# An attention stage over gathered rows: source rows copied one chunk later in ScalarE's order, logits apart from values in PSUM, bias in PSUM

**Profiler page.** One profiled execution on the slowest core, in us unless ns is written; L12 is line 12 of the kernel. 1 busy time (PEld: TensorE's weight loads), 2 busy tenths in 40 slices (PEclk: granted clock), 3 DMA queues, 4 the chain that ended last, 5 costly groups with the idle time before them and its releaser, 6 DMA issues.

```text
span 3191.8 us, 42482 instructions
## 1 busy us (share of the span) xinstructions
PE 1689.9 (53%) x10241; PEld 1442.9 (45%) x10241; DVE 1948.2 (61%) x3695; ACT 1180.3 (37%) x2741; POOL 2379.9 (75%) x2458
## 2 busy tenths in 40 slices
PE   3666665766666466666566566657676662000000
PEld 2555564656656455555355555535555542000000
DVE  6877785888888654545345444436887776633430
ACT  2666665455445433333232333315555441100000
POOL 6777777777777377777757777757777777777777
PEclk9999997555555677777677777758988885555555
DMA  4777674444444466566465565538787764221210
GB/s 140 227 219 215 206 227 130 148 153 143 157 153 133 172 210 200 192 207 201 141 215 194 196 214 194 190 110 274 261 268 257 251 206 159 93 74 66 78 55 19
DMA packets 291965, 554.23 MB, mean 174 GB/s; under 512 B 65759, under 2 KB 74205, under 8 KB 291838
## 3 DMA queue, kind: packets, MB, share of 16 engines
q1 hardware_dynamic: 216254, 478.05, 43.0%
q0 software_dynamic: 75584, 74.78, 10.8%
HBM read 309.38 MB, written 245.87 MB: 174 GB/s over the span
## 4 chain that ended last, share of the span: by engine, by line
POOL 43%; issue 15%; DMA 6%; DVE 2%; PE 1%; POOLq 1%; ACT 0%; SPq 0%; DVEq 0%; ACTq 0%
POOL GX L633 32%; POOL out_rows L677 10%; DMA GX<-tab_dram,ix 6%; POOL ix L595 0%; POOL G L633 0%; POOLq L677 0%; PE ps L901 0%; DVE B L1609 0%; PE ps L896 0%; DVE SS L1611 0%; DMA tab_dram<-yrow,seam_i 0%; PE ps L891 0%; DVE PR L1619 0%; DMA G<-in_x,ix 0%; DVE SS L1481 0%
## 5 line engine op out<-in xcount | busy, mean ns | idle before, releaser
L633 POOL DMA_INDIRECT GX<-tab_dram,ix x1176 | 1183.6, 1006 | 354.1 <-issue 340.0
L633 POOL DMA_INDIRECT G<-in_x,ix x392 | 396.6, 1012 | 117.9 <-issue 116.8
L677 POOL DMA_INDIRECT out_rows<-G,ix x392 | 385.8, 984 | 118.5 <-issue 117.9
L633 POOL DMA_INDIRECT GX<-in_x,ix x392 | 380.3, 970 | 118.1 <-issue 115.7
L755 PE MATMUL ps<-ident,G 128*128 128x128 f32 x1564 | 266.0, 298 | 49.1 <-DMA G<-tab_dram 30.6
L1607 DVE COPY B<-SS 128x64 f32<-128x64 f32 x84 | 19.9, 237 | 414.2 <-DMA GX<-tab_dram,ix 414.1
L1133 ACT ACTIVATE rows_sb<-DH 128x512 f32<-128x512 f32 x196 | 122.1, 623 | 343.9 <-DVE DH L1565 343.9
L755 PEld LDWEIGHTS ps<-ident,G 128*128 128x128 f32 x1564 | 200.6, 154 | 57.0 <-issue 51.9
L1565 DVE TENSOR_TENSOR DH<-ps,b_bc 128x512 f32<-128x512 f32 x196 | 130.3, 686 | 150.8 <-PE ps L934 150.8
L1029 ACT ACTIVATE junk_a<-ps,slotf 128x196 bf16<-128x196 f32 x392 | 161.1, 423 | 138.0 <-DVE isend L1405 138.0
L934 PE MATMUL ps<-W1b,TS 128*128 128x128 f32 (+1 forms) x782 | 132.1, 324 | 151.0 <-DVE DH L1565 151.0
(11 more groups left out here) (291 smaller groups left out, 4759.4 us busy)
## 6 DMA issues: line engine op xcount, KB each, us to landing
tab_dram<-rows_sb SPq DMA_DIRECT2D x291, 256.0 KB, 4.2
G<-tab_dram SPq DMA_DIRECT2D x291, 256.0 KB
tab_dram<-Y SPq DMA_DIRECT2D x84, 448.0 KB, 2.6
IN<-tab_dram SPq DMA_DIRECT2D x84, 448.0 KB
pre_dram<-PR SPq DMA_DIRECT2D x84, 448.0 KB, 5.7
IN<-srcT_dram SPq DMA_DIRECT2D x98, 256.0 KB
G<-in_x SPq DMA_DIRECT2D x97, 256.0 KB
rows_sb<-tab_dram SPq DMA_DIRECT2D x97, 256.0 KB
```

Of the source, the lines that this page charges most:

```text
L633: nc.gpsimd.indirect_dma_start(out=buf[:, b, t, :], out_offset=None, in_=table, in_offset=bass.IndirectOffsetOnAxis(ap=ix[:, b, t:t + 1], ...
L677: nc.gpsimd.indirect_dma_start(out=out, out_offset=bass.IndirectOffsetOnAxis(ap=ix2[:, b, t:t + 1], axis=0), in_=OB[:, b, t, :], in_offset ...
```

**Starting point.**

- median of 3 runs: 3197.39 us (3195.07 to 3203.76)
- the profiled execution: 3193.54 us, span 3191.8 us
- mean granted TensorE clock: 0.721 of full speed
- GpSimd busy: 2379.9 us, 75%
- VectorE busy: 1948.2 us, 61%
- TensorE busy: 1689.9 us, 53%
- ScalarE busy: 1180.3 us, 37%
- gathers of the attention stage: issued from 512.1 to 1029.8 us
- first gather of the first convolution: 1085.44 us

**Reference program.**

```python
hn = (inputs_node @ W_node).reshape(n, H, D)
he = (inputs_edge @ W_edge).reshape(-1, H, DE)
w_q = einsum('nhd,hd->nh', hn, attn_query)
w_k = einsum('nhd,hd->nh', hn, attn_key)
w_e = einsum('ehd,hd->eh', he, attn_edge)
logits = leaky_relu(w_k[src] + w_q[dst] + w_e, 0.01)
seg_max = segment_max(logits, dst)
ex = exp(logits - seg_max[dst])
attn = ex / segment_sum(ex, dst)[dst]
out = segment_sum(hn[src] * attn[:, :, None], dst).reshape(n, H * D) + bias
x = layernorm(x + out + inputs_node)
```

**Change tried.**

- In ScalarE's order the copy and the eviction of the source rows of chunk k+1 (was k+2) stand inside chunk k, behind the copies to NR and before the square; the other two evictions also move from chunk k+2 to k+1. SyncE prefetches two chunks instead of three.
- TensorE's order in a chunk is now: logit products of the two other inputs, transposes of the source rows, logit products of the source rows (signal `g_lg`), value products (a new signal, `g_val`), then the transposes of the next chunk's other inputs. Logits have a PSUM bank of their own; values fill two banks without gaps.
- VectorE adds the mask in one operation instead of three and multiplies values with weights in two instead of six. The bias is copied once to PSUM and read from there.

```diff
--- before.py
+++ after.py
@@ -236,12 +236,11 @@
         flat = ps[:, :, :].rearrange("p a b -> p (a b)")
         TRP = ps[:, 0, :], ps[:, 1, :]
         AB = flat[:, 1024:1024 + SW * C1].rearrange("p (f t) -> p f t", t=C1)
-        RD = ps[:, 7, 448:448 + H * C].rearrange("p (h t) -> p h t", t=C)
-        def hl(q0, q1):
-
-            at = 2048 + 512 * (q0 // 3) + PC * (q0 % 3)
-            return flat[:, at:at + PC * (q1 - q0)].rearrange("p (q c) -> p q c", c=PC)
-
+        RD = ps[:, 7, 512 - H * C:512].rearrange("p (h t) -> p h t", t=C)
+        HV = flat[:, 2048:2048 + W].rearrange("p (q c) -> p q c", c=2 * D)
+        LG = ps[:, 6, 0:7 * 2 * H]
+        LG3 = LG.rearrange("p (t h) -> p t h", h=H)
+        bias_p = ps[:, 7, 2 * P + 2 * SW:2 * P + 2 * SW + D]
         SM = ps[:, 7, :]
         TR1 = ps[:, 0, :]
         HS = flat[:, 512:512 + W]
@@ -263,7 +262,7 @@
             b_tr b_ev b_m b_z b_R
             c_tr c_ev c_m3 c_h3 c_o c_u c_sq c_var c_sd c_O
             idx_staged out_idx_staged turn
-            g_xc g_trx g_trd g_tre g_ev g_lg g_z g_de g_ex g_ab g_hsfree g_S
+            g_xc g_trx g_trd g_tre g_ev g_lg g_val g_z g_de g_ex g_ab g_hsfree g_S
             g_xdfree g_nr g_nrm g_c g_q g_v g_sd g_x1 g_y0
             flags_in l_gfree l_scan l_pre l_tr l_ev l_z l_y f_c f_q f_v f_sd f_o
             s_row s_ex_in s_ex s_mid s_midT s_prT s_mm s_c s_q s_v s_sd s_out s_stored""".split()
@@ -430,24 +429,21 @@
                 need(S["g_y0"], k + 1)
                 sp.dma_start(tab_slots(0, k), Y0[:, b]).then_inc(g_out[2][b], 16)
 
-            for k in range(3):
+            for k in range(2):
                 gat_load(k, k)
 
             def gat_four(j):
 
                 for b in range(R4):
                     k = j * R4 + b
-                    gat_load(k + 3, (b + 3) % R4)
+                    if not isinstance(k, int) or k + 2 < CH:
+                        gat_load(k + 2, (b + 2) % R4, cb=TB - (CH - 1) * C if isinstance(k, int) and k == CH - 3 else C)
                     store_state(k, b % 2)
                     if not (isinstance(k, int) and k == 0):
                         store_normed(k - 1, (b - 1) % 2)
 
             turns(sp, NB4 - 1, gat_four)
-            for k in range(CH - R4, CH):
-                if k == CH - R4:
-                    gat_load(CH - 1, 3, cb=TB - (CH - 1) * C)
-                store_state(k, k % 2)
-                store_normed(k - 1, (k - 1) % 2)
+            gat_four(NB4 - 1)
             store_normed(CH - 1, 1)
 
 
@@ -851,30 +847,38 @@
                                   ident[:, :])
                     last.then_inc(S[signal], 1)
 
-            def products(k, b):
-                b2 = b % 2
-                pe.wait_ge(S["g_ev"], k * 6 + 6)
+            def logits_part(b2, i, w, start=False, stop=False):
+                for q in range(7):
+                    last = mm(LG[:, q * 2 * H:(q + 1) * 2 * H], lhsT=TS[i][:, b2, q, :], rhs=w, start=start and q == 0, stop=stop,
+                              skip_group_check=True)
+                return last
+
+            def logits_of_inputs(k, b):
+
+                pe.wait_ge(S["g_ev"], k * 6 + 4)
                 if not (isinstance(k, int) and k == 0):
                     pe.wait_ge(S["g_z"], k)
+                logits_part(b % 2, 1, WA[:, 1, :], start=True)
+                logits_part(b % 2, 2, WA[:, 2, :])
+
+            def logits_and_values(k, b):
+                pe.wait_ge(S["g_ev"], k * 6 + 6)
+                logits_part(b % 2, 0, WM[:, 2 * D:PC], stop=True).then_inc(S["g_lg"], 1)
+                if not (isinstance(k, int) and k == 0):
                     pe.wait_ge(S["g_hsfree"], k)
                 for q in range(7):
-                    for i in range(3):
-                        if i == 0:
-                            last = mm(hl(q, q + 1)[:, 0, :], lhsT=TS[0][:, b2, q, :], rhs=WM[:, :],
-                                      start=True, stop=False, skip_group_check=True)
-                        else:
-                            last = mm(hl(q, q + 1)[:, 0, 2 * D:PC], lhsT=TS[i][:, b2, q, :], rhs=WA[:, i, :],
-                                      start=False, stop=(i == 2), skip_group_check=True)
-                last.then_inc(S["g_lg"], 1)
+                    last = mm(HV[:, q, :], lhsT=TS[0][:, b % 2, q, :], rhs=WM[:, 0:2 * D], start=True, stop=True)
+                last.then_inc(S["g_val"], 1)
 
             def gat_four(j):
                 for b in range(R4):
                     k = j * R4 + b
+                    logits_of_inputs(k, b)
                     transposed(k, b, j, 2)
+                    logits_and_values(k, b)
                     if not (isinstance(k, int) and k == CH - 1):
                         for i in range(2):
                             transposed(k + 1, (b + 1) % R4, j + (1 if b == R4 - 1 else 0), i)
-                    products(k, b)
 
             for i in range(2):
                 transposed(0, 0, 0, i)
@@ -1048,7 +1052,7 @@
             def evac(k, b, i):
 
                 if not (isinstance(k, int) and k < 2):
-                    act.wait_ge(S["g_lg"], k - 1)
+                    act.wait_ge(S["g_val"], k - 1)
                 for h, (q0, q1) in enumerate(((0, 4), (4, 7))):
                     act.wait_ge(S[("g_trd", "g_tre", "g_trx")[i]], k * 2 + h + 1)
                     fn(TS[(1, 2, 0)[i]][:, b % 2, q0:q1, :].rearrange("p q m -> p (q m)"), TRP[h][:, 0:(q1 - q0) * P], ACT.Copy).then_inc(S["g_ev"], 1)
@@ -1063,24 +1067,23 @@
                 b_next = (b + 1) % R4
                 act.wait_ge(S["g_de"], k + 1)
                 fn(RX[:, :, :], DE[:, :, :], ACT.Exp).then_inc(S["g_ex"], 1)
-                if not last:
-                    evac(k + 1, b_next, 2)
                 act.wait_ge(S["g_ex"], k + 1)
                 fn(AB[:, 0:D, 1:C1].rearrange("p (h d) t -> p h d t", d=HD),
                    RX[:, 0:H, :].unsqueeze(2).to_broadcast([P, H, HD, C]), ACT.Copy).then_inc(S["g_ab"], 1)
                 fn(AB[:, D:SW, 1:C1], RX[:, 0:H, :], ACT.Copy).then_inc(S["g_ab"], 1)
                 fn(B[:, D:SW, 1:C1], RX[:, H:2 * H, :], ACT.Copy).then_inc(S["g_ab"], 1)
-                if not (isinstance(k, int) and k >= CH - 2):
+                if not last:
                     for i in range(2):
-                        evac(k + 2, (b + 2) % R4, i)
+                        evac(k + 1, b_next, i)
                 if not (isinstance(k, int) and k == 0):
                     deviation(k - 1)
                 act.wait_ge(S["g_S"], k + 1)
                 act.wait_ge(g_out[0][b2], half * 16)
                 fn(NR[:, b2, :, D:SW], SS[:, b2, D:SW, 1:C1].rearrange("p h t -> p t h"), ACT.Copy).then_inc(S["g_nr"], 1)
                 fn(NR[:, b2, :, SW:GW], M[:, b2, :, 1:C1].rearrange("p h t -> p t h"), ACT.Copy).then_inc(S["g_nr"], 1)
-                if not (isinstance(k, int) and k >= CH - 2):
-                    sources(k + 2, (b + 2) % R4, j + (1 if b >= 2 else 0))
+                if not last:
+                    sources(k + 1, b_next, j + (1 if b == R4 - 1 else 0))
+                    evac(k + 1, b_next, 2)
                 act.wait_ge(S["g_c"], k + 1)
                 fn(Q[:, :, :], UU[:, b2], ACT.Square).then_inc(S["g_q"], 1)
 
@@ -1088,9 +1091,6 @@
             evac(0, 0, 1)
             sources(0, 0, 0)
             evac(0, 0, 2)
-            evac(1, 1, 0)
-            evac(1, 1, 1)
-            sources(1, 1, 0)
             for b in range(R4):
                 gat(b, b, 0)
             with act.Fori(1, NB4 - 1) as j:
@@ -1116,7 +1116,7 @@
             deviation(CH - 1)
             seam_norm(1)
 
-            act.wait_ge(S["g_lg"], CH)
+            act.wait_ge(S["g_val"], CH)
 
             def layer(l, j, s):
                 m = j * TURN + s
@@ -1448,14 +1448,10 @@
                 if not (isinstance(k, int) and k < 2):
                     dve.wait_ge(S["g_x1"], k - 1)
                 dve.wait_ge(g_in[b2], half * 48 + 48)
-                stt(out=UU[:, b2], in0=XD4[:, b], scalar=2.0, in1=over_rows(bias_bc[:, :], C), op0=ALU.mult,
+                stt(out=UU[:, b2], in0=XD4[:, b], scalar=2.0, in1=over_rows(bias_p, C), op0=ALU.mult,
                     op1=ALU.add).then_inc(S["g_xdfree"], 1)
                 dve.wait_ge(S["g_lg"], k + 1)
-                for q0, q1 in ((0, 3), (3, 6), (6, 7)):
-                    last = tt(Z[:, 2 * q0:2 * q1, :].rearrange("p (q s) h -> p q s h", s=2),
-                              hl(q0, q1)[:, :, 2 * D:PC].rearrange("p q (s h) -> p q s h", h=H),
-                              repeat(padneg[:, bass.ds(k * C + 2 * q0, 2 * (q1 - q0))].rearrange("p (q s) -> p q s", s=2), H), ALU.add)
-                last.then_inc(S["g_z"], 1)
+                tt(Z[:, :, :], LG3, repeat(padneg[:, cs], H), ALU.add).then_inc(S["g_z"], 1)
                 dve.wait_ge(S["g_z"], k + 1)
                 do(stt(out=LB[:, :, 1:C1].rearrange("p h t -> p t h"), in0=Z[:, :, :], scalar=0.01, in1=Z[:, :, :],
```

(14 more changed lines are left out.)

**Effect.** Faster: a run takes 0.95% less time than it did.

The changed kernel takes 3168.89 us (median of 4, 3163.17 to 3173.45) against 3197.14 us before (median of 4). The ratio is 0.9905, 95% interval [0.989, 0.992]: 28 us faster, twice the 14 us forecast, and at the lower edge of the range.

A forecast was written before the change was run, and what follows sets the result against it. The prediction took GpSimd's gathers to bound the attention stage. About 10 us off the stage's end plus 4 us from the bias in PSUM made 14 us of 3197, so 3183 us, expected range 3168 to 3196.

The forecast's parts named there:

- What bounds the stage: Attention stage: GpSimd's 392 gathers bound it, 18.4 us per chunk of 14; fewer or narrower VectorE operations alone are worth nothing.
- The tail: End of the attention stage: last big scan starts 10.3 to 13.8 us after the last copy, not 21.6; about 10 us gained.
- two terms: Last chunk's chain after its copy: transposes and their eviction about 2.3 us; seven value products 5.6 us at the low clock.
- The gathers held up: Gathers beside VectorE's two-SBUF-operand passes: 26 us excess in all; bias in PSUM removes one of some six, about 4 us.
- the sum: Whole kernel: 10 us from the stage's end plus 4 us from the bias in PSUM, 14 us of 3197.
- The way to the other side: Attention stage: later copy makes chunks serial chains exceeding 18.4 us in places, GpSimd waits for buffers; about 3211 us, slower 0.05.

**Why the prediction was half right.**

**What bounds the stage: right.** The prediction said that GpSimd's gathers bound it and that fewer or narrower VectorE operations are worth nothing. With the old order kept and everything else changed, the kernel took 3182.84 us, against 3186.0 us with the bias in PSUM alone; the mask and weight operations do not show.

**The tail: right, in mechanism and size.** The prediction said that with the copy one chunk later the last chunk but one no longer waits for the last gather, so that the last big scan starts 10.3 to 13.8 us behind the last copy instead of 21.6, worth 10 us. It started 12.5 us behind it, 9.1 us less, and from the last gather issued to the next layer's first one the time fell from 55.7 to 44.2 us. Putting the old order back alone brought the tail to 54.5 us. Inside the chain two terms were off in opposite ways: from the copy's end to the first logit product it took 3.4 us, not 2.3, and the seven value products took 3.3 us, not 5.6 (the low clock's figure; the granted clock there was 0.50). So that the total fits is in part luck.

**The gathers held up: the mechanism right, the term mis-sized by a factor of almost four.** The prediction took the 26 us of held-up gather time, divided it by six two-operand passes and gave the bias pass 4 us. The gather stretch fell by 15.5 us instead, and this is why the kernel gained 28 us and not 14. The division was the failing step. The time was not spread over six passes: before, `UU + NR` had 13.9 us of it and the bias pass 9.4, because the gathers come every 1.25 us and the passes every 1.1 to 1.3 us, so the two run in step and the same pass is hit again and again: `UU + NR` in 24 of the 26 chunks whose pass fell among the gathers, the bias pass in 11, every second one, where the copy of the gathers' indices moves a gather from 0.21 us ahead of the pass to 0.12 us into it. With the bias in PSUM alone, 10 gathers started at that same place and took 0.96 to 0.97 us instead of 1.80. Only a count of the long gathers by the pass in which they start shows this, and the rows for it were in the trace before.

**The two parts do not add, which the sum took for granted.** In the old order the bias in PSUM alone shortened the gather stretch by 13.0 us (3186.0 us, ratio 0.9956). In the new order taking it back cost 1.2 us of the stretch, and the kernel took 3171.15 us against the change's 3168.89, which the runs cannot tell apart. In the new order, with the logits ahead, the index copy lies some 8 to 9 us away from the bias pass, and that pass is hardly hit even with its bias in SBUF (3 gathers, 2.0 us). So the main cause of the 15.5 us is that the bias pass no longer holds gathers up (9.4 us of it), and the change secures this twice: either the bias in PSUM, or the new order together with the new products, would do for nearly all of it. The new order alone is no proof of the second: there the bias pass still held up 6 gathers, at a slower pace of chunks. The rest (`UU + NR` 10.9 us instead of 13.9, index copies 3.2 us in all instead of 6.0) came with the shift in rhythm. That the passes' position relative to the gathers is what decides was read from the starts in seven traces; no run moved a pass on its own.

**The way to the other side was real, but the change steps past it.** The prediction named it: the copy one chunk later makes the chunk a serial chain that may exceed the gathers' 18.4 us. With the order alone it did: 20.8 us a chunk and 3251.22 us, 51 us slower than before, and late in the stretch GpSimd waited for free buffers, 9.8 us in four waits. With the whole change but the values computed ahead of the logits it was 20.5 us a chunk and 3244.12 us. What makes the order pay is that VectorE gets its logits 3.3 us earlier, while TensorE still computes the values; the prediction counted this as worth nothing by itself, which holds in the old order only.

The Trainium skill, page "SBUF — State Buffer", section "Who interferes with whom", says that a VectorE instruction with two SBUF inputs contends with a GpSimd instruction that reads SBUF, and one with at most one, outside the modes that use both ports, does not. If a gather, which takes its indices from SBUF, counts as such an instruction, the traces agree: 11 gathers started 0.12 us into the bias pass with both operands in SBUF took about 1.80 us, and 10 at the same point with the bias in PSUM took 0.96 to 0.97.

**What to carry to other kernels.**

- Where indirect DMAs issued by GpSimd bound a stage, count the lengthened ones by the VectorE pass in which they start. The loss of one pass is what that count says, not a share of the whole; and because both engines run in step, a change of order can remove or create it without touching the pass.
- Moving a load or copy closer to its use shortens the drain at the end of a pipeline but lengthens the chain of every turn. Compare that chain with the bounding engine's pace first; the products that the next engine needs soonest belong in front.
- Parts of a change that act on the same loss should be tried both alone and taken away from the whole: here one part was worth 13 us one way and 1 us the other.

**What the runs showed of the hardware that was not expected.**

- A gather is sensitive near its start only. In the seven traces, all 200 gathers of the stage that started 0.06 to 0.9 us into a pass over 128x896 with two SBUF operands ended 0.81 to 0.85 us after the pass; all that started 0.05 to 0.3 us ahead of one took 0.94 to 0.98 us, and the pass its usual 1.08 to 1.09 us. Between 0.02 us ahead and 0.05 us into it one of the two gave way: either the gather (up to 1.88 us) or the pass (1.10 to 1.17 us). So a gather beside such a pass costs from 0 to 0.9 us, by its start alone.
- A long pass that reads one operand from PSUM held up no gather. Some 220 gathers started inside the 1.77 us pass that multiplies SS with a PSUM operand (L1486 before, L1481 after), at all places in it, and none took over 0.97 us.
- GpSimd's index copy of 128x28 words is held up by the same passes. In all 44 cases in which it started beside one (12 each before, with the bias in PSUM alone and with the old order, 5 with the order alone, 3 with the values first) it ended 0.06 to 0.07 us after the pass, and so took up to 0.50 us; otherwise it took 0.21 to 0.27 us.
